# Self-attention rewritten with keys in the partitions, and joined to the cross-attention in one program

## The chip, the cores and the metric

One core of a Trainium2 chip runs the whole kernel; the other cores are idle. The metric is the device time of one execution in microseconds (us), the median of several runs. The profile comes from one execution of its own, whose device time stands beside its span. PE is TensorE's matmul row, PEld its weight loads, DVE is VectorE, ACT is ScalarE, POOL is GpSimd and SP the engine that issues the DMAs.

## The reference, cut to what matters

A decoder layer with post-layernorm on x of 16 sequences x 56 tokens x 128 features (896 tokens), 16 heads of 8 features, all fp32:

```
x = layernorm(x + attn(x))          # self: softmax(q k^T / sqrt(8) + slope_h * (key - query)) v, then Wo
x = layernorm(x + xattn(x, ctx))    # cross: 1500 context keys for each sequence, mask added (all zero here)
x = layernorm(x + ffn(x))           # shared expert plus 8 routed experts, top 2, gelu
```

Only the first line and the beginning of the second are changed. The slope term has no causal mask: each query sees all 56 keys of its sequence. For a query, slope_h * (key - query) differs from slope_h * key by a constant, which a softmax doesn't see.

## The kernel before, in words

Weights, biases and x (as 128 features x 896 tokens) are loaded by SP in a row of DMAs (lines 272 to 282): first what the projections need, then all constants, the rows of biases and slopes, x by tokens, the mask, and the contexts of sequences 0 and 1 (750 KB each).

`self_attention` (line 208) is a block of its own, with a barrier at its end. q and k of all tokens are projected in two halves of 448 tokens (line 329). Then a software pipeline, `sweep` (line 252), runs over 8 pairs of sequences. Queries lie in the partitions. For each pair POOL copies q (line 301) and multiplies k by a head mask into 16 masked copies (line 306, twice), PE makes scores of 128 x 896 (line 362), DVE adds the slope term, takes the row maximum and subtracts it (lines 498, 504, 507), ACT takes the exponential (line 444), PE turns the probabilities (line 378), ACT copies them out of PSUM (line 440), PE multiplies them by masked values with a column of ones for the sum (line 403), DVE divides (lines 520, 525), PE turns the result (line 392) and DVE stores it in `att` (line 513). Keys of cross-attention for sequence 0 (`early_k`, line 195) are made at the end of that block in banks 2 to 4.

The rest is one program without blocks, written for each engine. Its beginning, `cross_attention` (line 674), is the join: the output projection of self-attention in two parts, of 4 and 3 tiles of 128 tokens (`first.multiply`, line 644), values of sequence 0 (`early_v`), the residual and the layernorm statistics on DVE (lines 654, 599, 604), the square root on ACT (line 614), the division on DVE (lines 620, 624), the turning on PE (line 664), a copy on ACT (line 671), the projection of the cross queries (line 868) and its reading on DVE (line 1027). Then largest q and k (lines 1032, 994) give an upper bound of the scores (`bound_terms`, `sum_terms` on PE at line 856, `take_bound`), which ScalarE subtracts in its exponential. From there a loop over the 16 sequences runs at the pace of PE: scores (line 826), exponentials (line 983), products (line 842) and the projections of the next sequence (lines 685, 694). A guard flag, computed from the bound and the mask, decides at the end whether a slower general path repeats the cross-attention and what follows.

At the end, SP stores the normalized output in two parts (line 1408), part 0 first.

Of the kernel before, what the change touches and what calls it, by code (L numbers as in the profile page):

```python
# [20 lines left out]
ALU = mybir.AluOpType  # L21
# [7 lines left out]
P = 128  # L29
B = 16  # L30
# [30 lines left out]

HEADROOM = 50.0
# [9 lines left out]
def shape_constants():  # L72
# [24 lines left out]
    for r in range(16):  # L97
        diag[r, r // DH] = 1
    parts = [("eye", eye), ("head", head), ("in_group", in_group.astype(np.float32)), ("dist", dist),
             ("own", own.reshape(P, -1)), ("sel", sel.reshape(P, -1)), ("down", down),  # L100
             ("diag", diag.reshape(P, -1))]
# [5 lines left out]


CONSTANTS, CONST_AT = shape_constants()
NCONST = CONSTANTS.shape[1]  # L110

# [10 lines left out]
def build(nc, x, x_t, ctx_t, mask, w_t, bias_cols, rows, router_t, experts, b1, b2, constants, out):  # L122
    with ExitStack() as top:
        def sem(name):
            return top.enter_context(nc.semaphore(name))

        def tensors(stack):
            return lambda name, shape, dt=F32: stack.enter_context(nc.sbuf_tensor(name, shape, dt))
# [8 lines left out]
        xt = sb("xt", [P, TOK])  # L137
# [7 lines left out]

        eye = c("eye")
# [23 lines left out]
        q_t = sm("q_t", [P, B, S])  # L170
        mask_in = sem("mask_in")
# [20 lines left out]
        early_done = sem("early_units_done")  # L192
        k0_ready = sem("early_k_ready")

        def early_k(pe, n):

            if n == 0:
                pe.wait_ge(ctx_in[0], 16)
            nc.tensor.matmul(ps[:, 2 + n, 0:KC], wts[:, WK2, :], ctx_buf[0][:, n * KC:(n + 1) * KC],
                             start=True, stop=True).then_inc(early_done, 1)  # L200

        def early_k_take(act, n):
            act.wait_ge(early_done, n + 1)
            nc.scalar.activation(k_t[0][:, n * KC:(n + 1) * KC], ps[:, 2 + n, 0:KC], ACT.Identity,
                                 bias=bias[:, BK2:BK2 + 1]).then_inc(k0_ready, 1)


        def self_attention():
            with ExitStack() as st:
# [13 lines left out]
                mask_sb = sa("mask_rows", [PQ, SK])  # L223

                rest_in = sem("x_rest_in")
                mask_done = sem("mask_max_ready")
# [42 lines left out]
                with nc.Block() as block:  # L269
                    @block.sync  # L270
                    def _(sp):
                        sp.dma_start(wts[:, WQ1:WV1, :], w_t[:, WQ1:WV1, :]).then_inc(x_in, 16)
# [12 lines left out]
                    def _(pool):  # L285
# [7 lines left out]
                        def step(j, u):  # L293
# [3 lines left out]
                            if there(j, 0):  # L297
# [6 lines left out]
                                for b in range(2):  # L304
# [3 lines left out]
                                                            ALU.mult).then_inc(heads_ready, 1)  # L308

                        sweep(step)(pool)  # L310
                        add_output_bias(ROW_BO1)

# [1479 lines left out]
```

## Time and profile before

| | |
|---|---|
| median of 3 runs | 472.76 us (471.78 to 474.07) |
| the profiled execution | 472.57 us |
| its span, first to last instruction | 471.3 us |
| mean granted TensorE clock | 0.964 |
| PE busy | 431.8 us, 92% |
| ACT busy | 264.8 us, 56% |
| DVE busy | 221.0 us, 47% |
| POOL busy | 72.2 us, 15% |

The profiled execution's 472.57 us is 1.27 us more than its span. Busy shares are averages over three stages: the self-attention to about 68 us, the cross-attention to about 350 us, the feed-forward part to the end. Granted clock 1.00 is 2.4 GHz, 0.50 is 1.2 GHz.

### The profile page before, as it was taken

What the parts mean: (1) busy time and instruction counts of PE and PEld (TensorE: products, weight loads), DVE (VectorE), ACT (ScalarE), POOL (GpSimd) and SP (SyncE); (2) the same over time, 40 slices, a digit from 0 to 9 for tenths busy, and PEclk for the clock granted to TensorE, in tenths of its full rate; (3) what the DMA queues carried; (4) which work ended last, traced back from release to release, by engine and by line L of the source; (5) the groups of instructions that cost most, each with busy time, mean ns of one, the idle gap of its engine ahead of it and who ended that gap; (6) DMA issues with size and microseconds to landing.
All of it is one profiled execution on the core that took longest, in us unless ns stands there. A gap on an engine that the chain in (4) does not pass through costs nothing.

```text
span 471.3 us, 17661 instructions
## 1 busy us (share of the span) xinstructions
PE 431.8 (92%) x7905; PEld 325.6 (69%) x7905; DVE 221.0 (47%) x505; ACT 264.8 (56%) x328; POOL 72.2 (15%) x79
## 2 busy tenths in 40 slices
PE   4578876899999999999999999999999999999993
PEld 1255554377677667766776677667477898999993
DVE  2689947245544553554455445543258432111114
ACT  1033443666776677668767777777457533444450
POOL 0967600000000000000000000020104003111102
PEclk9779997599999999999999999999999999999998
DMA  8400001001220121012201220201200003011001
GB/s 244 142 0 3 1 1 65 3 9 62 69 69 30 42 69 69 21 51 68 68 4 68 69 68 4 68 3 49 93 1 2 0 1 135 3 60 67 6 1 45
DMA packets 6956, 21.63 MB, mean 46 GB/s; under 512 B 1001, under 2 KB 3314, under 8 KB 6882
## 3 DMA queue, kind: packets, MB, share of 16 engines
q1 hardware_dynamic: 6882, 20.51, 13.2%
q8 instruction: 63, 1.03, 0.9%
q14 instruction: 11, 0.09, 0.1%
HBM read 20.05 MB, written 0.46 MB: 44 GB/s over the span
## 4 chain that ended last, share of the span: by engine, by line
PE 70%; issue 7%; DVE 3%; ACT 3%; POOL 1%; DMA 1%; POOLq 0%; ACTq 0%; DVEq 0%
PE ps L826 18%; PE ps L842 15%; PE ps L694 9%; PE ps L685 8%; PE ps L1503 8%; PE ps L1483 6%; PE ps L555 3%; ACT probs L983 2%; DVE xt L577 1%; DMA contexts_or_experts<-in_experts 1%; PE ps L856 1%; POOL y_cross L624 1%; PE ps L664 0%; PE ps L868 0%; DVE acc L1668 0%
## 5 line engine op out<-in xcount | busy, mean ns | idle before, releaser
L983 ACT ACTIVATE probs<-ps,shift 125x896 f32<-125x896 f32 x192 | 179.4, 1006 | 80.2 <-PE ps L826 80.2
L826 PE MATMUL ps<-q_own,k_t 32*125 32x224 f32 x1536 | 95.2, 377 | 2.5 <-ACT probs L983 2.4
L826 PEld LDWEIGHTS ps<-q_own,k_t 32*125 32x125 f32 x1536 | 66.6, 185 | 39.4 <-ACT probs L983 30.0
L842 PEld LDWEIGHTS ps<-probs,values 125*32 125x32 f32 x3072 | 75.5, 110 | 21.1 <-issue 15.4
L842 PE MATMUL ps<-probs,values 125*32 125x168 f32 (+1 forms) x3072 | 86.2, 260 | 0.2 <-ACT probs L983 0.2
L1570 ACT ACTIVATE hid<-ps,b 128x512 f32<-128x512 f32 (+1 forms) x72 | 42.8, 636 | 47.9 <-PE ps L1483 47.8
L1503 PE MATMUL ps<-contexts_or_experts,hid 128*128 128x128 f32 x504 | 59.3, 276 | 2.2 <-DVE acc L1668 1.8
L1503 PEld LDWEIGHTS ps<-contexts_or_experts,hid 128*128 128x128 f32 x504 | 58.4, 192 | 3.1 <-issue 2.0
L704 DVE COPY values<-ps 125x512 f32<-125x512 f32 x45 | 31.1, 692 | 44.7 <-PE ps L694 43.8
L694 PE MATMUL ps<-wts,contexts_or_experts 128*32 128x128 f32 (+1 forms) x1536 | 50.7, 273 | 0.0
L1668 DVE SCALAR_TENSOR_TENSOR acc<-ps,comb,acc 128x128 f32<-128x128 f32 x60 | 17.1, 345 | 71.5 <-PE ps L1503 71.5
L1483 PE MATMUL ps<-xt_part,w_part 128*128 128x512 f32 (+1 forms) x216 | 47.9, 371 | 0.4 <-POOL w_part L177 0.4
L685 PE MATMUL ps<-contexts_or_experts,wts 128*32 128x500 f32 x360 | 47.3, 597 | 0.0
L700 DVE TENSOR_SCALAR k_t<-ps,bias 128x500 f32<-128x500 f32 x45 | 33.3, 739 | 29.9 <-PE ps L685 29.9
L710 POOL TENSOR_TENSOR q_own<-q_t,const 128x224 f32<-128x224 f32 x16 | 8.9, 560 | 243.6 <-PE ps L826 220.7
L694 PEld LDWEIGHTS ps<-wts,contexts_or_experts 128*32 128x32 f32 (+1 forms) x1536 | 39.7, 109 | 4.3 <-issue 4.2
L1483 PEld LDWEIGHTS ps<-xt_part,w_part 128*128 128x128 f32 x216 | 38.2, 188 | 4.6 <-POOL w_part L177 0.6
L994 DVE TENSOR_REDUCE k_max_thirds<-k_t 128x1 f32<-128x500 f32 x48 | 32.1, 673 | 6.7 <-DVE k_t L700 4.6
L306 POOL TENSOR_TENSOR k_heads<-k,const 128x896 f32<-128x896 f32 x16 | 26.7, 1686 | 0.0
L444 ACT ACTIVATE sc<-sc 128x896 f32<-128x896 f32 x8 | 7.6, 950 | 29.5 <-DVE sc L507 29.5
L175 POOL TENSOR_TENSOR w_part<-contexts_or_experts,ones 128x512 fp32r<-128x512 f32 x9 | 9.4, 1039 | 73.6 <-DMA contexts_or_experts<-in_experts 72.0
L362 PE MATMUL ps<-k_heads,q_now 128*64 128x448 f32 x64 | 16.7, 651 | 4.0 <-POOL k_heads L306 4.0
(133 smaller groups left out, 301.3 us busy)
## 6 DMA issues: line engine op xcount, KB each, us to landing
contexts_or_experts<-in_ctx_t SPq DMA_DIRECT2D x16, 750.0 KB, 4.2
contexts_or_experts<-in_experts SPq DMA_DIRECT2D x9, 512.0 KB, 3.2
const<-in_constants SPq DMA_DIRECT2D x1, 738.0 KB, 5.5
mask_rows<-in_mask SPq DMA_DIRECT2D x1, 656.2 KB, 10.7
xt<-in_x_t SPq DMA_DIRECT2D x2, 224.0 KB, 3.1
xn<-in_x SPq DMA_DIRECT2D x1, 448.0 KB, 8.7
wts<-in_w_t SPq DMA_DIRECT2D x1, 384.0 KB, 4.9
out<-y_cross SPq DMA_DIRECT2D x1, 256.0 KB, 2.3
```

The source lines that it names most:

```text
L306: nc.gpsimd.tensor_tensor(k_heads[u][:, b], ks.unsqueeze(1).to_broadcast([P, H, S]), c("head").unsqueeze(2).to_broadcast([P, H, S]), ALU.m ...
L685: last = nc.tensor.matmul(ps[rows_, bank, 0:KC], wts[:, WK2, rows_], ctx_buf[u][:, n * KC:(n + 1) * KC], start=True, stop=True)
L694: last = nc.tensor.matmul(ps[32 * g:z, bank, i * P:(i + 1) * P], ctx_buf[u][:, t * KW + 32 * g:t * KW + z], wts[:, WV2, :], start=True, st ...
L700: return nc.vector.tensor_scalar(k_t[u][:, n * KC:(n + 1) * KC], ps[:, bank, 0:KC], bias[:, BK2:BK2 + 1], None, ALU.add)
L704: return copy(values[u][0:KW, 4 * n:4 * n + 4, 0:H * VC].rearrange("p t (h e) -> p t h e", e=VC)[:, :, :, 0:DH], ps[0:KW, bank, :].rearran ...
L826: last = nc.tensor.matmul(ps[0:KW, bank, at:at + GW], k_t[u][rows_, t * KW:(t + 1) * KW], q_own[u][rows_, :, :].rearrange("p h s -> p (h s ...
L842: last = nc.tensor.matmul(ps[32 * g:32 * g + 32, OUT_BANK, at:at + w], values[u][0:KW, t, VC * h:VC * h + 32], probs[j % 2][0:KW, bank, fi ...
L983: nc.scalar.activation(probs[j % 2][0:KW, 2 * pair:2 * pair + 2, :], ps[0:KW, 2 * pair:2 * pair + 2, 0:2 * GW], ACT.Exp, bias=shift[u][0:K ...
L994: nc.vector.tensor_reduce(k_max3[:, n:n + 1], k_t[u][:, n * KC:(n + 1) * KC], AX.X, ALU.max, apply_absolute_value=True).then_inc(kmax3_rea ...
L1483: last = nc.tensor.matmul(ps[:, f, 0:cols.stop - cols.start], w1_part[r][:, w, f * P:(f + 1) * P], xt_part[:, x_, cols], start=(w + x_ == ...
L1503: last = nc.tensor.matmul(to, hid[r][:, f, t * P:(t + 1) * P], w_exp[r][:, W2_AT + f * P:W2_AT + (f + 1) * P], start=(f == 0), stop=(f == ...
L1570: nc.scalar.activation(hid[r][:, f, cols], ps[:, f, 0:cols.stop - cols.start], ACT.Gelu_apprx_tanh, bias=b1_sb[:, FC * e + f:FC * e + f + ...
```

## The change: what it does

`self_attention` is written anew, and the old one stays as `general_self_attention` in the general path. There is no block and no barrier between it and the cross-attention.

- It works in 4 units of 4 sequences (224 tokens) and is written out without loops. Keys lie in the partitions, two halves (pairs of heads) of 64 rows. POOL multiplies q by a mask of 4 heads (128 x 896, one instruction for each unit). Scores are 32 matmuls for each unit, each with 64 columns of k from one group of 32 rows as weights and 112 columns of q. One exponential for each unit covers 4 banks (128 x 1792).
- The slope term becomes a factor exp(slope * position) on the key. DVE multiplies the values by it as it takes them out of PSUM (`take_v`, 4 instructions for each unit), and the weights `w_sp` of the sums hold it too.
- Row maxima are replaced by a bound for each half of the tokens, from squared norms: ACT squares q and k, PE sums them by head (`norms`), DVE reduces (`bound_terms`), PE spreads (`spread_terms`), DVE makes the shift (`take_bound`).
- Products are 8 matmuls of 224 columns for the sums and 32 of 56 columns for the values, all with 32 columns of weights. They come out with features in the partitions, so nothing is turned. `take_att` is a reciprocal of 128 x 224, a multiplication and a bias.
- PE's order is written out: the third unit's products stand ahead of the last scores, the fourth unit's products stand in the join behind `first.multiply(0)`.
- The early keys of cross-attention are made in the join too, in column groups (4 x 32), in banks 7, 0, 1; its early values in banks 3, 2, 0; the turning and the first q in bank 4.
- DMAs: the small constants go fourth; the large ones of the general path alone aren't loaded.
- The guard has a third term (largest slope at most 24/27.5), and the general path repeats all of it, self-attention too.
- The last stores go part 1 first, then part 0.

```diff
+            PROJ = ((5, 6), (7, 4))
+            V_BANK = (5, 7, 4, 7)
+            NORM_BANK = ((0, 1), (6, 7))
+            BOUND_BANK = 6
+            PV_BANK = (6, 5, 6, 5)
...
+            def products(pe, u):
+                pe.wait_ge(exp_done, u + 1)
+                pe.wait_ge(v_ready, 2 * u + 2)
+                if u == 0:
+                    pe.wait_ge(factors_set, 3)
+                    pe.wait_ge(bound_read, 2)
+                elif u > 1:
+                    pe.wait_ge(att_ready, u - 1)
...
+                def scores(u):
+                    pe.wait_ge(q_spread, u + 1)
+                    pe.wait_ge(k_ready, 1 if u < UNITS // 2 else 2)
+                    if u > 0:
+                        pe.wait_ge(exp_done, u)
+                    else:
+                        pe.wait_ge(top_ready, 2)
+                    for i in range(US):
+                        for half in range(2):
+                            for g in range(GROUPS):
+                                rows_ = slice(32 * g, 32 * g + 32)
+                                last = nc.tensor.matmul(
+                                    ps[64 * half:64 * half + 64, g, 2 * S * i:2 * S * (i + 1)],
+                                    k[rows_, US * u + i, :],
+                                    q_sp[u % 2][rows_, i, 2 * half:2 * half + 2, :].rearrange("p h q -> p (h q)"),
+                                    start=True, stop=True)
...
+                norms(0)
+                value_projection(0)
+                spread_terms(0)
+                scores(0)
+                norms(1)
+                spread_terms(1)
+                value_projection(1)
+                scores(1)
+                value_projection(2)
+                products(pe, 0)
+                scores(2)
+                value_projection(3)
+                products(pe, 1)
+                products(pe, 2)
+                scores(3)
...
+                for u in range(UNITS):
+                    act.wait_ge(scores_done, u + 1)
+                    act.wait_ge(shift_ready, 2 * (u // 2) + 2)
+                    if u > 1:
+                        act.wait_ge(pv_done, u - 1)
+                    nc.scalar.activation(probs[u % 2].rearrange("p g s h q -> p g (s h q)"),
+                                         ps[:, 0:GROUPS, 0:2 * US * S], ACT.Exp,
+                                         bias=shift[:, u // 2:u // 2 + 1]).then_inc(exp_done, 1)
...
+            def take_att(dve, u):
+                dve.wait_ge(pv_done, u + 1)
+                n = US * S
+                cols = slice(u * n, (u + 1) * n)
+                nc.vector.reciprocal(inv[:, :], ps[:, PV_BANK[u], 0:n]).then_inc(inv_ready, 1)
+                dve.wait_ge(inv_ready, u + 1)
+                nc.vector.tensor_tensor(att[:, cols], ps[:, PV_BANK[u], n:2 * n], inv[:, :], ALU.mult)\
+                         .then_inc(normed, 1)
...
+            def vector(dve):
+                take_q(dve, 0)
+                bound_terms(dve, 0)
+                take_q(dve, 1)
+                take_bound(dve, 0)
+                set_factors(dve)
+                bound_terms(dve, 1)
+                take_v(dve, 0)
+                take_bound(dve, 1)
+                take_v(dve, 1)
+                take_v(dve, 2)
+                take_att(dve, 0)
+                nc.vector.tensor_tensor(worst[:, :], bound[:, 0:1], bound[:, 1:2], ALU.max)
+                take_v(dve, 3)
+                take_att(dve, 1)
+                nc.vector.tensor_reduce(mask_max[0:PQ, :], mask_sb, AX.X, ALU.max, apply_absolute_value=True)
+                take_att(dve, 2)
```

The join, PE's order:

```diff
-                for part in range(2):
-                    first.multiply(part, part)
-                for n in range(NKC):
-                    early_v(n)
-                pe.wait_ge(k0_ready, 1)
-                first.turn(pe, 0, 2)
-                project_q(0)
-                pe.wait_ge(v0_ready, NKC)
+                early_k(0)
+                pe.wait_ge(first_sums.att_ready, 3)
+                first.multiply(0, PRODUCT_BANK[0])
+                first_sums.last(pe)
+                early_k(1)
+                early_k(2)
+                early_v(0)
+                pe.wait_ge(consts_in, 16)
+                first.turn(pe, 0, TURN_BANK)
+                project_q(0)
+                pe.wait_ge(first_sums.att_ready, UNITS)
+                first.multiply(1, PRODUCT_BANK[1])
+                early_v(1)
+                early_v(2)
                 pe.wait_ge(terms_ready, 1)
                 sum_terms()
```

The join, ACT's order:

```diff
+                early_keys(0)
+                early_keys(1)
+                first.norm.deviation(act, 0)
+                early_keys(2)
                 early_values(0)
-                first.norm.deviation(act, 0)
-                first.take_turned(act, 0, 2)
+                first.take_turned(act, 0, TURN_BANK)
                 first.norm.deviation(act, 1)
```

The join, DVE's order:

```diff
-                first.take_product(dve, 0, 0)
+                dve.wait_ge(first_sums.residual_ready, 1)
+                first.take_product(dve, 0, PRODUCT_BANK[0])
+                first_sums.take_att(dve, UNITS - 1)
                 first.norm.apply(dve, 0)
-                first.take_product(dve, 1, 1)
+                first.take_product(dve, 1, PRODUCT_BANK[1])
                 for n in range(NKC):
                     dve.wait_ge(k0_ready, n + 1)
                     largest_k(0, n)
```

The guard's third term, on DVE at the end of the cross-attention:

```diff
+                nc.vector.tensor_reduce(slope_max[:, :], row[:, ROW_SL:ROW_SL + H], AX.X, ALU.max,
+                                        apply_absolute_value=True).then_inc(bad_ready, 1)
+                nc.vector.tensor_scalar(bad[:, 2:3], slope_max[:, :], SLOPE_LIMIT, None, ALU.is_le)\
```

The order of the last stores:

```diff
-                for part, (a, z) in enumerate(PARTS_OF_X):
+                for part in (1, 0):
+                    a, z = PARTS_OF_X[part]
```

## Rows read from the trace of the kernel before

**Rows 1.** The page: busy time by engine; shares of the chain.
```profile
PE 431.8 (92%) x7905; PEld 325.6 (69%) x7905; DVE 221.0 (47%) x505; ACT 264.8 (56%) x328; POOL 72.2 (15%) x79
...
PE 70%; issue 7%; DVE 3%; ACT 3%; POOL 1%; DMA 1%; POOLq 0%; ACTq 0%; DVEq 0%
```
**Rows 2.** Windows: us from the span's start, busy time by engine, PEclk, DMA.
```profile
40.00:45.00 5.00, 4.18 (x55) 2.78 (x55) 4.90 (x9) 2.26 (x5) 3.57 (x5) 1.00 0.00 0
80.00:85.00 5.00, 4.30 (x36) 3.27 (x37) 1.24 (x7) 1.08 (x2) 0.00 (x0) 0.50 0.22 87
```
**Rows 3.** Timeline (start, us, instructions) of one step of the old loop.
```profile
54.88 1.09 DVE L504 TENSOR_REDUCE row_max<-sc 128x16 f32<-128x896 f32 x1
...
56.34 1.70 PE L362 MATMUL ps<-k_heads,q_now 128*64 128x448 f32 x8
...
59.25 1.09 DVE L504 TENSOR_REDUCE row_max<-sc 128x16 f32<-128x896 f32 x1
...
59.59 1.11 PE L403 MATMUL ps<-v_own,p_t 112*64 112x18 f32 x32 [0.28 <-ACT p_t L440]
```
**Rows 4.** Timeline of the beginning.
```profile
6.06 0.68 DVE L456 TENSOR_SCALAR q<-ps,bias 128x448 f32<-128x448 f32 x1 [5.18 <-PE ps L329]
7.48 0.68 DVE L460 TENSOR_SCALAR k<-ps,bias 128x448 f32<-128x448 f32 x1 [0.73 <-PE ps L329]
...
7.61 1.28 ACT L423 ACT_TABLE_LOAD   x1 [7.61 <-DMA wts<-in_w_t]
...
9.39 0.68 DVE L460 TENSOR_SCALAR k<-ps,bias 128x448 f32<-128x448 f32 x1
...
12.83 1.20 POOL L301 COPY q_now<-q 128x112 f32<-128x112 f32 x1 [11.76 <-DMA xn<-in_x]
```
**Rows 5.** Groups by line and shape from 0 to 90 us.
```profile
L306 POOL TENSOR_TENSOR k_heads<-k,const 128x896 f32<-128x896 f32 x16 | 26.7, 1686 | 0.0
...
L444 ACT ACTIVATE sc<-sc 128x896 f32<-128x896 f32 x8 | 7.6, 950 | 29.5 <-DVE sc L507 29.5
L485 DVE TENSOR_TENSOR v_own<-ps,const 112x128 f32<-112x128 f32 x16 | 3.8, 280 | 0.0
...
L204 ACT ACTIVATE k_t<-ps,bias 128x500 f32<-128x500 f32 x3 | 2.0, 683 | 1.5 <-PE ps L199 1.5
...
L475 DVE TENSOR_REDUCE mask_max<-mask_rows 112x1 f32<-112x1500 f32 x1 | 1.7, 1717 | 0.0
```
**Rows 6.** The chain in order of time, in the cross-attention's loop at full clock.
```profile
95.86 0.97 PE ps L685 x8
96.83 1.15 PE ps L842 x48
97.98 0.88 PE ps L694 x32
```
**Rows 7.** All instructions of line 577 (count, min/median/max ns).
```profile
L577 DVE RECIPROCAL xt<-ps x1: 3358/3358/3358, 334.4 to 334.4; 128x512 f32<-128x512 f32 x1
```
**Rows 8.** Timeline of the join.
```profile
70.13 2.83 PE L694 MATMUL ps<-wts,contexts_or_experts 128*32 128x128 f32 x96
...
71.88 1.28 ACT L614 ACT_TABLE_LOAD   x1
...
74.75 0.55 DVE L654 TENSOR_TENSOR outs<-ps,xn 128x384 f32<-128x384 f32 x1
...
75.89 2.07 PE L868 MATMUL ps<-xt,wts 128*128 128x512 f32 x2 [0.68 <-ACT xt L671]
76.15 1.80 DVE L994 TENSOR_REDUCE k_max_thirds<-k_t 128x1 f32<-128x500 f32 x3
...
80.14 0.31 PE L856 MATMUL ps<-terms,ones 128*32 128x16 f32 x8 [2.17 <-DVE terms L1002]
...
85.69 2.80 ACT L983 ACTIVATE probs<-ps,shift 125x896 f32<-125x896 f32 x3
```
**Rows 9.** Timeline of the end of the kernel.
```profile
468.22 0.95 SPq L1408 DMA_DIRECT2D out<-y_cross  x2
```

More of the change, by code:

```diff
@@ L170, in build @@
         q_t = sm("q_t", [P, B, S])
+        q_own = [sm(f"q_own_{u}", [P, HPG, S]) for u in range(2)]
         mask_in = sem("mask_in")
@@ L188, in add_output_bias, with general_self_attention @@
                                            row[:, at:at + P].unsqueeze(1).to_broadcast([P, NT, P]), ALU.add)
[L192 to L208, printed above, removed]
+        def general_self_attention():
             with ExitStack() as st:
@@ L671, in take_turned, with cross_attention @@
                 nc.scalar.copy(xt[:, a * P:z * P], ps[:, bank, 0:(z - a) * P]).then_inc(self.xt_ready, 1)
[L674 to L680 removed]
+        def cross_attention(own, ffn, first_sums):
+            k_max = own("k_max", [P, 1])
+            k_max3 = own("k_max_thirds", [P, NKC])
+            terms = own("terms", [P, H])
+            bound = own("bound", [P, 1])
+            shift = [own(f"shift_{u}", [P, 1]) for u in range(2)]
             def k_matmul(u, n, bank):
@@ L724, in cross_attention @@
             y = outs[:, 0, :, :].rearrange("p b s -> p (b s)").rearrange("p (t d) -> p t d", d=P)
-            first = Projection("self", WO1, y, sp_, xn)
+            first = Projection("self", WO1, y, own, xn)
+            early_done = sem("early_units_done")
+            k0_ready = sem("early_k_ready")
             q_flat = q_t.rearrange("p b s -> p (b s)")
@@ L1307, in _, with general_queries @@
                         gather_g.take(dve, 0, 1)
+        def general_queries(y, stack):
+            first = Projection("self_general", WO1, y, stack, xn)
+            q_projected = sem("q_projected_g")
+            q_flat = q_t.rearrange("p b s -> p (b s)")
+            with nc.Block() as block:
+                @block.gpsimd
+                def _(pool):
+                    pool.wait_ge(first.turned, 2)
+                    add_output_bias(ROW_BO2)
+                @block.tensor
+                def _(pe):
+                    for part, (a, z) in enumerate(PARTS_OF_X):
+                        first.multiply(part, part)
+                        first.turn(pe, part, 2 + part)
+                        pe.wait_ge(first.xt_ready, part + 1)
+                        nc.tensor.matmul(ps[:, 4 + part, 0:(z - a) * P], wts[:, WQ2, :], xt[:, a * P:z * P],
+                                         start=True, stop=True).then_inc(q_projected, 1)
+                @block.scalar
+                def _(act):
+                    for part in range(2):
+                        first.norm.deviation(act, part)
+                        first.take_turned(act, part, 2 + part)
+                @block.vector
+                def _(dve):
+                    for part, (a, z) in enumerate(PARTS_OF_X):
+                        first.take_product(dve, part, part)
+                        first.norm.apply(dve, part)
+                        dve.wait_ge(q_projected, part + 1)
+                        nc.vector.tensor_scalar(q_flat[:, a * P:z * P], ps[:, 4 + part, 0:(z - a) * P],
+                                                bias[:, BQ2:BQ2 + 1], SCALE, ALU.add, ALU.mult)
         class FeedForwardMemory:
```

441 lines of the change are left out of this document (336 added, 105 removed).

## The prediction

> **What bounds the kernel now.** The page comes first [rows 1]: PE is busy 92% of the span and holds 70% of the chain, DVE 47%. That is an average over stages, so the windows of 5 us come next [rows 2]. At 40 us, in the self-attention, DVE is busy 4.90 of 5.00 us and PE 4.18. One step of the old loop, from one row maximum to the next, takes 59.25 - 54.88 = 4.37 us [rows 3], and there are 8. In that stretch DVE is the bound (slope, maximum, subtraction, division, values), with PE close behind. The beginning is late as well: POOL waits until 12.83 us for constants and x by tokens [rows 4], and the first pair's chain then runs alone. What follows the self-attention is a chain through the join: the table load for the square root at 71.88 us, the turning, the projection of q at 75.89 and `sum_terms` (line 856) at 80.14; the first cross exponential starts at 85.69 [rows 8]. From there PE's loop is untouched by the change. So I predict one number, the start of `sum_terms`, and carry everything behind it over.
>
> **The change part by part. The start.** q and k of half 0 are ready at 6.06 and 7.48 us, as before [rows 4]. ACT now waits for k, then loads its table (1.28 [rows 4]) and reads k (a 128x500 costs 0.68 [rows 5], so 448 columns some 0.63), then squares q and k, 0.55 each: the squares stand at 10.1 and 10.7 us. Two sums over heads on PE, 448 columns each, cost 0.75 each (half the pace of the 8 instructions for 4 matmuls in two column halves, 1.70 us [rows 3]): 11.8. DVE reduces (0.6 and a small one twice), PE spreads: scores(0) starts at 13.0. Square is in no row; if it needed a table of its own, two more loads of 1.28 would come in, most of them on this path. I take none, because Copy, Identity and Exp already share one load here. POOL's mask of q is 128x896, 1.69 us [rows 5], from 6.8 us, so two units are masked at 10.2, hidden. The DMAs that POOL waited for until 12.83 are no longer in front of anything: the small constants are fourth in the queue.
>
> **A unit on PE.** No row has 32 rows x 64 columns of weights in both row and column tiles. Bounds for the 64 instructions of scores: 24 ns each, the pace of 48 instructions in 1.15 us [rows 6], and 35 ns, the pace of 32 instructions with 64 columns of weights in 1.11 us [rows 3]: 1.5 to 2.2 us. The second is nearest, with the same weights; I take 2.1. Products: 8 matmuls of 224 columns, as much as two thirds of line 842's 48 instructions (0.77), and 64 instructions of 56 columns at 24 to 35 ns (1.5 to 2.2): 2.3 to 3.0, taken at 2.6, nearer to the 24 because the weights have 32 columns as line 842's. Values: 16 instructions, 0.5. A unit has 5.2 us. Before, a pair had 4.37 [rows 3], so 4 units against 8 pairs is 21 against 35 us.
>
> The Trainium skill (TensorEngine Tiling (Array Packing), Key Properties) says that a change of the tiling mode drains TensorE. This order has some 25 changes; at 0.1 us each, an estimate of the size of the hops in rival (b), they would be 2.5 us and the time 451.0. The chain steps from column tiles to the products at 96.83 us with nothing between them (95.86 + 0.97 = 96.83 [rows 6]), so the trace does not show a drain there, and the sum holds none.
>
> **The order in the middle.** scores(0) 13.0 to 15.1; exp(0) of 1792 elements lies between 0.95 x 2 and less [rows 5], 1.8: to 16.9. norms(1) 15.1 to 16.6; DVE's two reductions, 1.4, then the spread: PE idles 1.2 us; values 17.9 to 18.4. From scores(1) at 18.5 on PE is the bound: scores(1) to 20.6, values 21.1, products(0) 23.7, scores(2) 25.8, values 26.3, products(1) 28.9, products(2) 31.5, scores(3) 33.6, early_k(0) 34.5 (0.97 for 8 instructions [rows 6]). Each exponential (1.8) lies beside the products, since that of unit 2 has 25.8 to 28.9: this is what the order written out buys, and without it products(2) would wait behind scores(3).
>
> **The wait that comes instead.** `first.multiply(0)` needs `take_att(2)`. A reciprocal of 128x512 costs 3.36 us [rows 7], so 128x224 costs 1.5; with the multiplication and the bias at 0.4 each (448 columns cost 0.68 [rows 4]) take_att is 2.3. DVE after products(1) at 28.9: take_v(3), four of 0.28 [rows 5], to 30.1; take_att(1) 32.4; the mask's maximum 1.72 [rows 5], 34.1; take_att(2) 36.4. PE is idle from 34.5 to 36.5. Queued behind it are products(3) and two early keys. multiply(0), as many columns as the 0.88 [rows 6], to 37.4; products(3) to 40.0 (its exponential ends at 35.5, hidden); early_k(1) to 40.9; ACT reads it, 0.7, and only then, behind it in ACT's order, may it load the square root's table: 41.7.
>
> **The join.** From that load to `sum_terms` the old trace has 80.14 - 71.88 = 8.26 us [rows 8], with the projection of q at 2.07 us (1.2 GHz). Before, the second part's product, its statistics (74.75 to 76.15, 1.40 us) and the largest keys (1.80) on DVE lay in the shadow of the turning and of that projection [rows 8]. Now `multiply(1)` stands behind the projection on PE, and DVE reads q only after all three: 1.3 (3 tiles at 1.2 GHz) + 1.4 + 0.2 + 1.8 + gaps 0.3 = 5.0 us that become visible. What goes from the join is 96 instructions of early values ahead of the turning (2.83 us [rows 8]); they lay beside DVE's statistics and gave little. sum_terms: 41.7 + 8.3 + 5.0 = 55.0.
>
> **The clock.** In the old trace PEclk is 0.50 at 80 to 85 us [rows 2], after the thin stretch of the join, and 1.00 in the loop of small matmuls. The new front has one thin place more, the wait at 34.5 us. If the clock falls there, products(3) and early_k(1), 3.5 us, take up to 7.0; it may also hold. I add 1.4, less than half. That gives 56.4, and 80.1 - 56.4 = 23.7 us less.
>
> **The end.** The guard's third term costs DVE some 0.35 us where it stands idle for PE, and is hidden. Two stores are issued from 468.22, 0.95 us for both [rows 9]; part 1 is ready earlier, so the store that waits is now issued 0.47 earlier: 0.4 less. Sum: 472.57 - 23.7 - 0.4 = 448.5 us for the profiled execution, whose time is 0.19 under the median of the runs.
>
> **The rivals.** (a) Everything at the low end: the clock holds through the front and the projection of q (1.4 and 2.6 less), scores at 24 ns (the units' 4 x 0.6 less, half of it lost in the wait for DVE): some 443. For it: 1.00 in the old loop, which had gaps too. (b) Small hops: about 40 dependent steps from start to join, at 0.1 us more each than I gave them, or Square's table loads: 452.5 to 453. For it: none of these hops has a row of its own, and I gave most of them nothing. (c) The clock stays at 1.2 GHz from 13 us on: PE's 20.6 us before the wait and 3.5 behind it double, less 3.5 for the waits that vanish and the 1.4 given: about 467. Against it: the units have PE busy over 85%, more than the old loop. (d) The other side, slower: the row tiles with column halves do not run beside each other, and the clock is low as well. Then 32 matmuls of 112 columns in four passes are 6.0 us at 2.4 GHz and 12.0 at 1.2; with products 5.2 and values 1.0 a unit is 18.2 us, 13.0 over mine: 448.5 + 52 = 500. It decides from 5.2 + 23.7 / 4 = 11.1 us for a unit. Against it: row groups at line 826 and column groups at line 842 each overlap in the old trace. (e) The change does not do what it says: the guard sends the execution to the general path, with a second self-attention and cross-attention behind the first. Worked out from the reference's inputs, the squared bound is at most 1494, so the shift's bound is 1494 x 0.5 / 30 + 15 = 39.9, under 54, and the largest slope 0.707 is under 0.873. Then it is not taken; if it were, hundreds of us.
>
> **How the numbers follow.** Forecast 448.5, chance 0.45; (a) 0.20; (b) 0.25; (c) 0.06; (d) 0.03; (e) 0.01. The range for 8 in 10 goes from 441 (a, with the issue floor for products too) to 457 ((b) with both its causes), and leaves out (c), (d), (e) and the tails. 0.5% is 2.4 us, about what a measurement of this kernel can tell from no change. Faster by more than that: 0.95, within it 0.01, slower 0.04.
>
> **What would show it.** In the new profile: scores(0) at 13 us; units of 5.2 us on PE between 18 and 34; PE idle some 2 us before `first.multiply(0)`, released by DVE; the table load of the square root near 42; `sum_terms` at 56; its distance to the first cross exponential still near 5.5 us; the rest of the kernel the same to 1 us. A unit far from 5.2, PEclk 0.5 in the middle, or a table load ahead of the first square would prove single steps wrong; a `sum_terms` outside 49 to 64 the whole.

## The result

The changed kernel takes 446.12 us, the median of 4 runs (445.30 to 447.58), against 472.37 us before (4 runs, 471.78 to 474.07). The ratio is 0.9442, 95% interval 0.9403 to 0.9481: 26.3 us faster, where 448.5 and 24.3 were forecast. The profiled execution took 446.94 us, its span is 445.6.

The page of the changed kernel: the span, busy time by engine, TensorE's clock in 40 slices, the chain's shares [rows 1].

```profile
span 445.6 us, 17977 instructions
...
PE 413.8 (93%) x8151; PEld 316.3 (71%) x8151; DVE 196.0 (44%) x482; ACT 256.4 (58%) x307; POOL 49.9 (11%) x61
...
PEclk9898769999999999999999999999999999999998
...
PE 77%; DVE 8%; issue 8%; ACT 4%; DMA 1%; POOL 1%; SPq 0%; POOLq 0%; ACTq 0%; DVEq 0%
```

PE lost 18 us of busy time, DVE 25, POOL 22. DVE's share of the chain rose from 3% to 8%: the new front hangs on it more than the old one did, as the following lines show. They are the timeline of the front (start, us, instructions, and in brackets the engine's idle time before and who ended it).

```profile
13.29 1.13 PE L688 MATMUL ps<-hid 32*64 32x112 f32 x64
...
18.15 0.39 PE L674 MATMUL ps<-terms,ones 16*128 16x16 f32 x2 [2.12 <-DVE terms L763]
...
19.23 1.80 PE L688 MATMUL ps<-hid 32*64 32x112 f32 x64
...
22.01 1.07 PE L630 MATMUL ps<-hid,sum_weights 128*32 128x224 f32 x16
...
22.91 0.96 PE L636 MATMUL ps<-hid 128*32 128x56 f32 x64
...
23.80 1.13 PE L688 MATMUL ps<-hid 32*64 32x112 f32 x64
...
28.95 1.56 DVE L810 RECIPROCAL inv<-ps 128x224 f32<-128x224 f32 x1
...
31.22 1.71 DVE L838 TENSOR_REDUCE mask_max<-x_and_y_cross 112x1 f32<-112x1500 f32 x1
...
32.85 1.55 DVE L810 RECIPROCAL inv<-ps 128x224 f32<-128x224 f32 x1
...
35.25 1.47 PE L943 MATMUL ps<-wts,att 128*128 128x128 f32 x8 [3.17 <-DVE att L815]
...
41.29 1.28 ACT L913 ACT_TABLE_LOAD   x1
...
45.30 1.25 PE L1180 MATMUL ps<-xt,wts 128*128 128x512 f32 x2 [0.68 <-ACT xt L967]
...
47.87 0.56 DVE L950 TENSOR_TENSOR outs<-ps,xn 128x384 f32<-128x384 f32 x1 [3.62 <-PE ps L943]
...
50.99 0.74 DVE L1355 TENSOR_SCALAR q_t<-ps,bias 128x512 f32<-128x512 f32 x1
...
53.02 0.31 PE L1158 MATMUL ps<-terms,ones 128*32 128x16 f32 x8 [2.44 <-DVE terms L1330]
...
58.46 2.80 ACT L1311 ACTIVATE probs<-ps,shift 125x896 f32<-125x896 f32 x3
```

A unit of scores (64 instructions, line 688) takes 1.13 us, the one at 19.23 us 1.80; its products (lines 630 and 636) go from 22.01 to 23.8. PE waits 3.17 us for DVE ahead of the first output projection (line 943). The projection of q ends at 45.30 + 1.25 = 46.55, but DVE reads it only at 50.99. `sum_terms` (line 1158) starts at 53.02, 27.1 us before the 80.14 of [rows 8], and the first cross exponential at 58.46 against 85.69, 27.2 us before. The gain is all in the front; the cross-attention and the feed-forward part give back some 0.5 (the last tile of part 0 is ready at 441.53 against 468.19, 26.7 us earlier), and the end gives back 1.0 more, since the span is 25.7 shorter.

The windows of the changed kernel (start and end, busy time of PE, PEld, DVE, ACT, POOL, PEclk, DMA share, GB/s) show the same place [rows 2].

```profile
18.00:24.00 6.00, 5.85 (x194) 4.89 (x202) 2.71 (x12) 1.75 (x1) 2.76 (x2) 0.72 0.11 39
24.00:31.00 7.00, 6.39 (x304) 5.21 (x293) 6.65 (x15) 1.76 (x1) 2.27 (x5) 1.00 0.02 5
32.00:35.20 3.20, 0.08 (x4) 0.00 (x0) 3.12 (x4) 1.46 (x2) 0.00 (x0) 1.00 0.00 0
35.20:39.70 4.50, 4.45 (x92) 3.46 (x96) 1.84 (x9) 0.00 (x0) 0.00 (x0) 0.62 0.02 5
```

From 32.0 to 35.2 PE does next to nothing and DVE is busy 3.12 of 3.20 us. Right behind it the granted clock is 0.62 on average: PE fell from 2.4 to 1.2 GHz after that idle time, and rose again within the stretch.

The 0.72 of the first window is another fall: PE stands idle for 2.12 us up to 18.15, and from 19 to 22 us the granted clock is 0.50, so that the second unit of scores takes 1.80 us. This one comes and goes. In ten executions with that same idle time (2.12 or 2.13 us) the clock fell behind it in five and stayed at 1.00 in five. A comparison of two single traces below is therefore only good where both did the same.

### The profile page after: what moved, and what is told of

It reads as the page before. It is cut to its first block, busy times and chain, and to the rows that moved or that the text cites. A ratio compares the mean times of both kernels' runs of the same rounds, so it can differ in the third digit from the quotient of the medians.

```text
span 445.6 us, 17977 instructions
## 1 busy us (share of the span) xinstructions
PE 413.8 (93%) x8151; PEld 316.3 (71%) x8151; DVE 196.0 (44%) x482; ACT 256.4 (58%) x307; POOL 49.9 (11%) x61
## 4 chain that ended last, share of the span: by engine, by line
PE 77%; DVE 8%; issue 8%; ACT 4%; DMA 1%; POOL 1%; SPq 0%; POOLq 0%; ACTq 0%; DVEq 0%
PE ps L1128 19%; PE ps L1144 16%; PE ps L980 9%; PE ps L989 9%; PE ps L1871 9%; PE ps L1851 6%; PE ps L857 3%; ACT probs L1311 2%; DVE inv L810 1%; DMA contexts_or_experts<-in_experts 1%; DVE xt L879 1%; PE ps L700 1%; PE ps L1158 1%; PE ps L943 1%; PE ps L630 1%
## 5 line engine op out<-in xcount | busy, mean ns | idle before, releaser
L1144 PEld LDWEIGHTS ps<-probs,values 125*32 125x32 f32 x3072 | 75.9, 111 | 21.3 <-issue 15.4
L989 PE MATMUL ps<-wts,contexts_or_experts 128*32 128x128 f32 (+1 forms) x1536 | 51.8, 277 | 0.0
L980 PE MATMUL ps<-contexts_or_experts,wts 128*32 128x500 f32 x384 | 50.2, 596 | 0.0
L1322 DVE TENSOR_REDUCE k_max_thirds<-k_t 128x1 f32<-128x500 f32 x48 | 32.1, 673 | 6.7 <-DVE k_t L995 4.4
L1348 DVE COPY outs<-ps 128x224 f32 (+1 forms) x16 | 6.3, 392 | 30.0 <-PE ps L1144 30.0
L857 PE MATMUL ps<-outs,const 128*128 128x512 f32 (+1 forms) x32 | 13.0, 548 | 1.1 <-DVE xt L879 0.8
L744 ACT ACTIVATE hid<-ps,shift 128x1792 f32<-128x1792 f32 x4 | 7.0, 1749 | 11.2 <-PE ps L688 11.2
```

The source lines that it names most:

```text
L857: last = nc.tensor.matmul(ps[:, bank, 0:self.n], sel[:, kind, j, :], outs[:, j, :, :].rearrange("p b s -> p (b s)")[:, self.cols], start=( ...
L980: last = nc.tensor.matmul(ps[rows_, bank, 0:KC], wts[:, WK2, rows_], ctx_buf[u][:, n * KC:(n + 1) * KC], start=True, stop=True)
L989: last = nc.tensor.matmul(ps[32 * g:z, bank, i * P:(i + 1) * P], ctx_buf[u][:, t * KW + 32 * g:t * KW + z], wts[:, WV2, :], start=True, st ...
L1144: last = nc.tensor.matmul(ps[32 * g:32 * g + 32, OUT_BANK, at:at + w], values[u][0:KW, t, VC * h:VC * h + 32], probs[j % 2][0:KW, bank, fi ...
L1322: nc.vector.tensor_reduce(k_max3[:, n:n + 1], k_t[u][:, n * KC:(n + 1) * KC], AX.X, ALU.max, apply_absolute_value=True).then_inc(kmax3_rea ...
```

## The experiments

The first run is the mark: the changed kernel once more.

> The changed kernel as it is, once more, as the mark for the runs beside it: 446 us within 1.

445.35 us (6 runs, 444.69 to 446.01), ratio to the kernel before 0.9445 (0.9420 to 0.9469). Differences below are against 445.35. The runs on the order, the mask and the stores were measured beside it, on one chip. The runs on the general path, the join and the table load and the last one were measured on another chip (the kernel before took 471.84 there and 472.07 here, by the medians), and the three single executions on a third (470.98), so their differences are good to about 1 us. Two rows of the mark, whose clock did not fall at 19 us:

```profile
34.18 1.77 PE L943 MATMUL ps<-wts,att 128*128 128x128 f32 x8 [3.33 <-DVE att L815]
...
52.30 0.31 PE L1158 MATMUL ps<-terms,ones 128*32 128x16 f32 x8 [2.78 <-DVE terms L1330]
```

**PE's written order undone: scores(3) ahead of products(2).**

```diff
                 products(pe, 1)
-                products(pe, 2)
                 scores(3)
+                products(pe, 2)
```

> The changed kernel with scores(3) put back ahead of products(2) on PE. Theory PE, my prediction's: PE is the bound in the middle and the products must not wait behind the scores: first.multiply(0) starts 1 to 2 us later, total 1 to 2 us more. Theory DVE: from 24 to 35.2 us DVE goes through values, divisions and the mask without a gap, and reaches take_att(2) at 32.85 us, where products(2) would be done at 31.1 us even in this order: no change, within 0.3 us, first.multiply(0) at 35.2 us.

444.83 us, ratio 0.9440 (0.9415 to 0.9465): no difference. The timeline of this kernel:

```profile
26.16 0.85 PE L688 MATMUL ps<-hid 32*64 32x112 f32 x38
...
27.79 0.62 PE L688 MATMUL ps<-hid 32*64 32x112 f32 x26 [0.77 <-issue]
28.34 0.96 PE L630 MATMUL ps<-hid,sum_weights 128*32 128x224 f32 x16
...
29.89 1.71 DVE L838 TENSOR_REDUCE mask_max<-x_and_y_cross 112x1 f32<-112x1500 f32 x1
...
33.91 1.47 PE L943 MATMUL ps<-wts,att 128*128 128x128 f32 x8 [2.88 <-DVE att L815]
```

The third unit's products now start at 28.34 and end near 30.1, and DVE still comes to them only behind the mask, at 31.5. The output projection starts at 33.91, no later than the mark's 34.18. The order of PE gives nothing here, because DVE is the bound.

**The mask's maximum out of DVE's way.**

```diff
                 take_att(dve, 1)
-                dve.wait_ge(mask_in, 16)
-                dve.wait_ge(mask_done, 1)
-                nc.vector.tensor_reduce(mask_max[0:PQ, :], mask_sb, ...)
                 take_att(dve, 2)
...
                 first.norm.apply(dve, 0)
+                first_sums.largest_mask(dve)
                 first.take_product(dve, 1, PRODUCT_BANK[1])
```

> The changed kernel with the mask's maximum (1.71 us on DVE) moved from ahead of take_att(2) into the join, behind norm.apply(0), where DVE waits 3.6 us for PE. Theory DVE: first.multiply(0) starts 1.7 us earlier, at 33.5 us, and the total falls by 1.7 us. Theory PE: PE or ACT would be next after less than that, at 32.1 us at the earliest (early_k(0) ends there), so PE does not stand against the full 1.7 either; if PE bounded the middle, nothing would be gained. The clock may give or take 1 us.

442.83 us, ratio 0.9391 (0.9364 to 0.9419): 2.5 us less. Timeline and one window of this kernel:

```profile
30.13 1.55 DVE L810 RECIPROCAL inv<-ps 128x224 f32<-128x224 f32 x1
...
32.54 1.16 PE L945 MATMUL ps<-wts,att 128*128 128x128 f32 x8 [1.70 <-DVE att L815]
...
39.84 1.71 DVE L841 TENSOR_REDUCE mask_max<-x_and_y_cross 112x1 f32<-112x1500 f32 x1
...
49.05 0.31 PE L1160 MATMUL ps<-terms,ones 128*32 128x16 f32 x8 [2.78 <-DVE terms L1332]
```

```profile
33.00:38.00 5.00, 4.92 (x135) 3.14 (x133) 4.01 (x12) 1.70 (x2) 0.00 (x0) 1.00 0.02 5
```

The output projection starts 34.18 - 32.54 = 1.6 us earlier, the mask's own length. PE's wait shrank from 3.3 to 1.7 us, and the clock stayed at 1.00 where it fell in the changed kernel and in the mark. From there to `sum_terms` it is 16.5 us instead of 18.1, the rest of the gain. `sum_terms` is 3.3 us earlier than the mark's 52.30, of which 2.5 are left at the end. So the theory that DVE bounds the middle holds, and the mask was on the path with its whole length.

**The division left out.** `take_att` without its reciprocal.

```diff
-                nc.vector.reciprocal(inv[:, :], ps[:, PV_BANK[u], 0:n]).then_inc(inv_ready, 1)
+                nc.vector.tensor_scalar(inv[:, :], ps[:, PV_BANK[u], 0:n], 0.0, 1e-20, ALU.mult, ALU.add).then_inc(inv_ready, 1)
```

> The changed kernel with the four reciprocals of 128x224 in the self-attention (1.56 us each on DVE) replaced by a constant, written by an instruction of the same shape, some 0.4 us: it leaves the division out. Theory DVE: three of them lie ahead of first.multiply(0); 3 x 1.16 = 3.5 us go from DVE's queue, but early_k(0) ends on PE at 32.1, so first.multiply(0) starts at 32.1 to 32.5 instead of 35.2; the fourth, in the join, lies beside the early keys. Total 3 us less or somewhat more, if the clock holds. Theory PE: under 1 us.

One execution: 443.44 us, and the output projection started at 34.07, not at 32.1 to 32.5. My sum had left out that DVE's queue waits for products(1) ahead of take_v(3); with a slower PE there (1.2 GHz from 18 to 25 us in this run) products(1) ended at 28.7, and from then on take_v, take_att(1), the mask and take_att(2) are one run of DVE work even with cheap divisions. Inconclusive on size: one execution, with a clock of its own.

**The stores.** Part 0 first again.

```diff
-                for part in (1, 0):
+                for part in (0, 1):
```

> The changed kernel with the last stores in the old order, part 0 first. Theory A, my prediction's step: the new order issues the store that waits 0.47 us earlier, so this kernel is 0.4 us slower than the changed one. Theory B, from the changed kernel's trace, where 4.1 us pass from the last tile of part 0 to the end against 3.1 before: the new order costs, and this kernel is 1 us faster. Theory C: the tail after the last byte varies by itself, and the two are the same within 0.3 us.

446.42 us (445.42 to 448.05), ratio 0.9478 (0.9448 to 0.9508): 1.1 us more by the medians, with intervals that overlap. In its profile 4.8 us pass from the last tile of part 0 (439.91) to the end (444.7), against 4.0 in the mark. That pair alone would give 0.8 us, but the same distance is 4.0 to 4.6 us in the ten executions with part 1 first and the general path in place. From the last tile to the last byte stored it is 2.7 and 2.8 us with part 0 first (the kernel before, this one) and 2.0 to 2.5 us in the eleven executions with part 1 first. So the traces speak for the new order helping, by some 0.2 to 0.8 us where 0.4 was expected; the medians point the same way without being clear of noise. The loss at the end has another cause.

**The general path taken out.** The branch not taken holds only a barrier.

```diff
         with nc.If(again > 0):
             nc.all_engine_barrier()
-            with nc.Block() as block:
...
-                    block.vector(repeat.vector)
         nc.sync.wait_ge(first_stored, 32)
```

> The changed kernel without the general path's instructions (the branch that is not taken holds only a barrier). Theory tail: from the last byte stored to the last instruction 1.9 us pass in the changed kernel and 0.4 in the one before; if that is the jump over the longer general path, this kernel ends 1 to 1.5 us earlier, 444.5. Rival: the branch's length costs nothing, same within 0.4 us as the changed kernel.

443.57 us, ratio 0.9381 (0.9333 to 0.9429): 1.8 us less than the mark by the medians, on another chip. Within the traces, from the last tile to the end, it is 2.3 us here and 4.0 in the mark. Last windows of the changed kernel, and then of this one:

```profile
443.00:443.80 0.80, 0.00 (x0) 0.00 (x0) 0.00 (x0) 0.00 (x0) 0.00 (x0) 0.50 0.69 222
443.80:444.20 0.40, 0.00 (x0) 0.00 (x0) 0.00 (x0) 0.00 (x0) 0.00 (x0) 0.50 0.17 41
444.20:445.60 1.40, 0.00 (x0) 0.00 (x0) 0.00 (x0) 0.00 (x0) 0.00 (x0) 0.50 0.00 0
```

```profile
441.80:442.70 0.90, 0.00 (x0) 0.00 (x0) 0.00 (x0) 0.00 (x0) 0.00 (x0) 0.50 0.86 273
442.70:443.10 0.40, 0.00 (x0) 0.00 (x0) 0.00 (x0) 0.00 (x0) 0.00 (x0) 0.50 0.01 1
```

In the changed kernel the stores' last packet is through at 443.7 and the end is 1.9 us later; here the data ends before 442.8 and the last instruction at 443.1. The tail goes away with the general path's instructions. The 41 GB/s in the second window of the changed kernel are no data. The view of the DMA queues from 443.7 to 444.3 us has one queue (packets, MB, share of the 16 engines):

```profile
q14 instruction: 2, 0.02, 11.1%
```

These are two packets of a queue that carries instructions. They pass at or behind the last byte stored in each of the eleven executions with the longer general path, whose tails are 1.9 to 2.1 us. There are none in the last 6 us without that path. In the kernel before, with a shorter one, one such packet passes at 470.8, beside the last data, and the tail is 0.4. So it looks as if the end waits for instructions that have to be fetched; that the engine waits for these very packets is not shown.

**The join reordered.**

```diff
                 early_v(0)
+                early_v(1)
+                early_v(2)
                 pe.wait_ge(consts_in, 16)
                 first.turn(pe, 0, TURN_BANK)
...
                 first.multiply(1, PRODUCT_BANK[1])
-                early_v(1)
-                early_v(2)
...
                 first.norm.apply(dve, 0)
-                first.take_product(dve, 1, PRODUCT_BANK[1])
...
                 bound_terms(0)
-                first.norm.apply(dve, 1)
+                first.take_product(dve, 1, PRODUCT_BANK[1])
                 take_bound(0, 0)
+                first.norm.apply(dve, 1)
```

On ACT the values 1 and 2 are read ahead of the second square root.

> The changed kernel with the join reordered: on PE the early values 1 and 2 stand ahead of the turning; on DVE the largest keys, q and the bound come before the second part's product and statistics; ACT reads the values before the second square root. Theory join, my prediction's step of 5.0 us: these 4.4 us between the projection of q and its reading are on the path, so sum_terms comes 3.5 to 4.4 us earlier and the total falls by 3 to 4 us. Rival: what is behind (turning and projecting the second part, its table load) sets the start of the exponentials anyway, and the total falls by under 1 us.

441.39 us, ratio 0.9333 (0.9283 to 0.9383): 4.0 us less. Its timeline:

```profile
46.67 0.75 DVE L1355 TENSOR_SCALAR q_t<-ps,bias 128x512 f32<-128x512 f32 x1 [0.48 <-PE ps L1180]
...
48.57 0.55 DVE L950 TENSOR_TENSOR outs<-ps,xn 128x384 f32<-128x384 f32 x1
48.71 0.26 PE L1158 MATMUL ps<-terms,ones 128*32 128x16 f32 x8 [1.41 <-DVE terms L1330]
```

q is read as soon as it is projected, 4.3 us earlier than in the changed kernel, though the output projection was not earlier here (35.44). The step of 5.0 us in my sum was a real cost of the change, 4.4 us, and it can be had back.

**The table load for the exponential.** One exponential of 128x1 ahead of the second part's copy.

```diff
                     early_values(n)
+                nc.scalar.activation(table_touch[:, :], eps[:, 0:1], ACT.Exp)
                 first.take_turned(act, 1, PROJ_BANK)
```

> The changed kernel with one exponential of 128x1, whose result nobody reads, ahead of the second part's copy on ACT, so that the table load of 1.28 us lies where ACT waits for PE (5.4 us). Theory path: the load stands between the copy and the first exponential and is on the path: exponentials start 1.28 us earlier, total 1.3 us less. Rival: PE is busy with the projection of the second q until the same moment, and its clock rises no earlier; under 0.5 us.

442.96 us, ratio 0.9365 (0.9318 to 0.9412): 2.4 us less. Its timeline:

```profile
51.89 1.28 ACT L1302 ACT_TABLE_LOAD   x1
...
56.41 0.48 ACT L967 COPY xt<-ps 128x384 f32<-128x384 f32 x1 [3.02 <-PE ps L960]
56.78 2.81 ACT L1313 ACTIVATE probs<-ps,shift 125x896 f32<-125x896 f32 x3
```

The load lies in ACT's wait, and the exponential starts 0.37 us behind the copy's start, against 58.46 - 56.67 = 1.79 in the changed kernel: 1.4 us, which confirms the path. The other 1 us of the median is not explained, and may lie within the difference between the chips. In this trace `sum_terms` starts at 54.24, 1.2 us later than in the changed kernel, and the first cross scores behind it make that up: they take 1.41 us at a granted clock of 1.00, where they took 2.62 at 0.50. No theory of mine had foreseen it.

**Two runs on the price of a unit.** First each score matmul split in two, the same columns with twice the instructions:

```diff
-                                last = nc.tensor.matmul(ps[64 * half:64 * half + 64, g, 2 * S * i:2 * S * (i + 1)], ...)
+                                for hh in range(2):
+                                    last = nc.tensor.matmul(ps[64 * half:64 * half + 64, g, 2 * S * i + S * hh:2 * S * i + S * (hh + 1)], ...)
```

> The changed kernel with each of the 32 score matmuls split in two of 56 columns: twice the instructions (128), the same columns. The unit of scores took 1.13 us for 64 instructions, 17.7 ns each, where I had 2.1. Theory issue: instructions or weight loads set its pace: 2.2 to 2.3 us for 128. Theory columns: 32 x 112 columns in four passes on 8 tiles are 0.75 us of streaming, and latency is the rest: 1.1 to 1.3 us for 128. The total stays within 1 us of the changed kernel either way, since DVE is the bound from 24 to 35 us.

One execution, 448.68 us. Its timeline has

```profile
13.33 1.97 PE L689 MATMUL ps<-hid 32*64 32x56 f32 x128
...
24.24 1.13 PE L689 MATMUL ps<-hid 32*64 32x56 f32 x71
27.02 1.04 PE L689 MATMUL ps<-hid 32*64 32x56 f32 x57 [1.64 <-issue]
```

128 instructions take 1.97 us, 15.4 ns each, against 1.13 for 64. With the same columns that is 1.74 times the time, between my two figures and nearer to the 2.2 of the first: at this size the number of instructions sets most of the pace. My second expectation failed: the total rose by some 3 us instead of staying. PE stops in the middle of a unit for 1.64 us on "issue", waiting for nothing that the profile shows, and the output projection starts at 38.75. The slack under DVE's bound is small enough that 0.84 us for each unit, and such stops, use it up. The DMA view has a hint at what the stops are. Each of the five in this trace (they end at 20.04, 23.42, 27.02, 30.56 and 34.25) is followed 1.0 to 1.2 us later by one packet of the queue `q8 instruction`, and no other such packet passes from 18 to 36 us. That fits an engine that has come to the end of the instructions it holds; no run tests it.

Then the same matmuls in another order, four in a row in one tile:

```diff
-                    for i in range(US):
+                    for g in range(GROUPS):
                         for half in range(2):
-                            for g in range(GROUPS):
+                            for i in range(US):
```

> The changed kernel with the score matmuls in another order: four in a row in one tile (same 32 rows, same column half), then the next tile. It is the price of rival (d) by itself. Theory overlap: matmuls run beside each other only in different tiles, so one unit takes 32 x 0.187 = 6.0 us, less what the ends of runs overlap: 4.5 to 6 us, and the total rises by 10 to 17 us, because PE then bounds the middle. Rival: PE reorders across them, and the unit stays under 2 us, total unchanged.

One execution, 459.46 us: 13 to 14 us more. Its timeline:

```profile
13.22 4.94 PE L688 MATMUL ps<-hid 32*64 32x112 f32 x64
...
45.44 4.06 PE L688 MATMUL ps<-hid 32*64 32x112 f32 x64
```

4.1 to 4.9 us for the same 64 instructions, four times as long, and one of 7.40 with the clock at 1.2 GHz. Rival (d) names a real mechanism. Here, neighbours in the written order ran beside each other only when they went to different tiles; the changed kernel writes them so, which is why (d) did not come. Four in a row in one tile also write one PSUM bank, and this run does not separate the two. Against the bank as the cause: the 64 product instructions of line 636 in the changed kernel go to four column tiles in turn, all in one bank, and take 0.96 us, 15 ns each.

**Together.** Mask, the join's order on DVE, both table touches, the first square root ahead of the second early keys, the turning ahead of early_k(2) and of the values on PE, and on DVE the normalization ahead of take_att(3).

```diff
                 early_k(1)
-                early_k(2)
-                early_v(0)
                 pe.wait_ge(consts_in, 16)
                 first.turn(pe, 0, TURN_BANK)
+                early_k(2)
                 project_q(0)
+                early_v(0)
...
                 early_keys(0)
-                early_keys(1)
+                nc.scalar.activation(table_touch[:, 0:1], eps[:, 0:1], ACT.Sqrt)
                 first.norm.deviation(act, 0)
+                early_keys(1)
...
                 first.take_product(dve, 0, PRODUCT_BANK[0])
+                first.norm.apply(dve, 0)
                 first_sums.take_att(dve, UNITS - 1)
```

> The changed kernel with all that the trace points to: the mask's maximum behind the second normalization, a table touch for the square root and one for the exponential where ACT waits, the first square root ahead of the second early keys, turning ahead of early_k(2) and of the values on PE, division ahead of take_att(3) on DVE, then largest keys, q and the bound before the second part's product. Theory path: 1.7 (mask) + 3.0 (square root and turning) + 3.5 (join) + 1.3 (table) = 9.5 us less, about 436. Rival: PE's clock at 1.2 GHz in the denser join and PE's own work (values behind the projection) take half of it: about 441.

434.70 us (432.84 to 436.81), ratio to the kernel before 0.9196 (0.9148 to 0.9244), 10.7 us under the mark. Timeline and one window of this kernel:

```profile
33.33 1.28 ACT L1296 ACT_TABLE_LOAD   x1
33.64 1.16 PE L945 MATMUL ps<-wts,att 128*128 128x128 f32 x8 [1.71 <-DVE att L815]
...
42.40 0.74 DVE L1359 TENSOR_SCALAR q_t<-ps,bias 128x512 f32<-128x512 f32 x1
...
44.47 0.23 PE L1161 MATMUL ps<-terms,ones 128*32 128x16 f32 x8
...
48.00 2.81 ACT L1315 ACTIVATE probs<-ps,shift 125x896 f32<-125x896 f32 x3
```

```profile
31.00:45.00 14.00, 11.44 (x228) 6.87 (x225) 11.96 (x30) 7.49 (x11) 1.08 (x2) 1.00 0.01 3
```

The first cross exponential starts at 48.00 instead of 58.46, and the clock is 1.00 all the way through the join. (It fell from 19 to 23 us, as in the changed kernel.) The sum of expected parts was 9.5; the rest fits the clock that held in the join, but no run separates it.

## Why the prediction was right

The single number of the argument, the start of `sum_terms`, came at 53.02 us against 55.0 before and 56.4 with the clock's allowance. That is 3.4 us early. The rest of the kernel and its end gave 1.8 us of it back, which the forecast had not: 0.5 in the cross-attention and feed-forward part, 1.4 at the end. So the mechanism was right, but that the profiled execution is only 1.6 us off the forecast (446.94 against 448.5) is in part luck: two errors of opposite sign. By the steps:

- **The start** was right to 0.3 us: scores(0) at 13.29 against 13.0. One table load, none for Square; POOL's masks were hidden.
- **A unit on PE** was mis-sized. At full clock scores took 1.13 us, not 2.1; products 1.8, not 2.6; values 0.7, not 0.5: 3.6 against 5.2. Since neighbours overlap, a whole unit from scores(1) to scores(2) took 3.35 us in the mark (18.96 to 22.31). In the changed kernel's trace it took 4.57 (19.23 to 23.80), because the clock was at 1.2 GHz from 19 to 22 us; the prediction had asked for exactly that sign, PEclk 0.5 in the middle, and had reckoned with a fall only at 34.5. I took the pace of 64-column weights at line 403 (35 ns an instruction) and put 24 ns as the floor. The runs show 17.7 ns, and 15.4 in the kernel with split matmuls. The 24 ns of line 842 are no limit on instructions: with the same 32 columns of weights, the 64 instructions of 56 columns at line 636 took 15 ns each. Line 842's are half of 56 and half of 168 columns.
- **The wait for DVE** was right in mechanism and in length: DVE, not PE, sets the start of `first.multiply(0)`. From take_v(3) to the end of take_att(2) I had 7.5 us (28.9 to 36.4), and it took 7.5 (27.70 to 35.19): the reciprocal 1.56 against 1.5, the mask 1.71 against 1.72, take_v 1.21 against 1.1. It began 1.2 us early, because PE's units were faster, so the output projection came at 35.25 against 36.5 (34.18 in the mark, with the clock at 1.00 in the units). The rest of PE's faster units turned into a longer wait, 3.17 against 2.0. I had said that PE is the bound from 18.5 on, and that the order written out buys time; the run with the order undone shows neither.
- **The table load of the square root** came at 41.29, against 41.7 and 43.1 with the clock's 1.4. The stretch from the output projection to it took 6.04 us, where I had 5.2 and 1.4. At full clock, in the kernel with the mask moved, it took 4.4, so the fall of the clock behind the wait cost 1.6 us: the allowance was about right, and the work was some 0.8 smaller than I had it.
- **The join.** From the table load to `sum_terms` it took 11.7 us against 13.3. Of that, 4.4 lie between the end of the projection of q and its reading, against 5.0, shown to be on the path by the reordered join. The projection of q, for which I had kept the old 2.07 us, ran at 1.25.
- **The drain** between tiling modes was put at nothing, from rows that can't show it: the step at 96.83 us goes from one group with 128 rows and 32 columns to another with 32 columns. The new trace does cross between modes, from products (32 columns, to 23.87) to scores (32 rows x 64 columns, from 23.80), to values (64 columns, from 24.85) and to products (from 25.82), and leaves no gap at any of the three. So nothing was the right term.
- **The end** was wrong in sign. I had 0.4 us less; from the last tile to the end it is 4.07 us against 3.1. The stores' new order gives some 0.2 to 0.8, but a tail of 1.9 us behind the data came in, which the kernel without the general path does not have. I had counted the general path as free because it isn't taken.

Rival (a) had part of the truth (a faster unit, a faster projection), and the time lies between it and the forecast: 446.1 from 443 and 448.5. Its own bound on the units was still too slow. Its 2.6 us for a full clock in the projection of q was not worked out; the runs at full clock show some 1.6 (the projection 1.12 against 2.07, the second part's product 0.83 against 1.49). Of (c) there was only the half clock from 19 to 22 us; (b), (d) and (e) did not come.

## What to carry to other kernels

When an engine's work is rewritten, add up the queue of its neighbour in the written order before fine-tuning the engine's own order: here 1.7 us of a maximum that nobody needed until the end stood ahead of the division that PE waited for, and moving it gave more than its length, since PE's clock then held. Small things that wait for a late input (a projection's second part, a table load) belong behind what is needed first. Code that is never run need not be free: here a longer branch that is not taken cost some 1.7 us at the end of the kernel.

## What the runs showed of the hardware

- At a granted clock of 1.00, PE took matmuls of 32 rows x 64 columns of weights at 15.4 to 17.7 ns an instruction when neighbours went to different tiles, and at 63 to 77 ns (4.06 and 4.94 us for 64) when four in a row went to the same tile. At 0.50 it was 28 ns (1.80 us for 64) and 116 ns (7.40 us).
- Ahead of the first output projection, an idle time of 2.9 to 3.3 us was followed by a fall of the clock to 0.50 in all seven executions that had it. One of 1.7 us was followed by 1.00 in three, one of 1.9 us (with split matmuls) by a fall. Behind the 2.1 us at 16 to 18 us it fell in five executions of ten. So an idle time of about 2 us alone did not decide.
- Straight-line code on PE stopped at times within a unit, 0.77 us with the order undone and 1.64 us with twice the instructions, with nothing shown to wait for. In the latter each stop was followed by one packet of the queue `q8 instruction`, 1.0 to 1.2 us later. Its cause wasn't tried.
- Between the last byte stored and the last instruction lie 0.4 us in the kernel before, 0.3 us without the general path, and 1.9 to 2.1 us with the longer one, with two packets of the queue `q14 instruction` at or behind the last byte.
